# Key biases 384 columns wide over stored zeros, circuit operations joined, experts four batches at a time, slot outputs turned on the chip

## The diff under test

1. Key bias: each unit's block of key biases is taken relative to the value beyond the clip on its far side (the near blocks now use a score product that holds that value), so that part of it is zero. It is computed, copied and stored with 384 columns (256 in the first and last block of queries) where it had 512 (384). The store goes along the diagonal (row pitch 513 numbers, starting one further in each row) into DRAM that four DMAs fill with zeros in the embed block; the read is straight. The key table grows from 516 to 768 columns per head.
2. Circuit: operations of one level whose operands and results stand at equal steps are joined into one instruction over 2 or more 128x64 tiles; the sines and cosines lie tile by tile. The padded features are set and copied on GpSimd.
3. Experts: four batches are worked at once in 4 rounds, on 128 partitions where one batch had 32; normalising is shared with GpSimd; the programs of this block are written out, not looped.
4. Mix: the experts' outputs are computed as columns, copied, transposed by TensorE and kept in SBUF; the store to DRAM and the load back are gone. Mixing uses 32 rows per batch.

Cut to its core:

```diff
@@ circuit @@
+def circuit_batches(steps, levels, ends, first, place):
+    ...
+        for k in sorted(range(len(row)), key=lambda k: -row[k][4]):
+            n = row[k][4]
+            cost = (0.16 + 0.067 * n, 0.22 + 0.13 * n)
+            e = 0 if time[0] + cost[0] <= time[1] + cost[1] else 1
+            engines[k] = e
+            time[e] += cost[e]
...
-                for i in ids_[len(ids_) - n:]:
-                    circuit_step(pool, i).then_inc(s_lvl[1], 1)
+                for part in mine:
+                    circuit_step(pool, part).then_inc(s_lvl[1], 1)
...
+            sp.wait_ge(s_zero, 1)
+            for ib in range(IB):
+                at = 2 * P if ib < IB // 2 else 0
+                sp.dma_start(dram["ubD"][ib].rearrange("a k p c -> p (a k) c")[:, :, at:at + P],
+                             zero[:, None, :].to_broadcast([P, B, P])).then_inc(s_zd, 16)
@@ attention @@
         def columns(ib):
-            return slice(P if ib == 0 else 0, UC - P if ib == IB - 1 else UC)
+            return slice(0, 2 * P if ib in (0, IB - 1) else BAND)
...
             def write_key_bias(g):
-                sp.dma_start(dram["ubD"][ib, k].rearrange("k p c -> p k c")[:, :, cols],
-                             UK[:, g % UR, :, cols]).then_inc(s_uw[g % UR], 16)
+                at = bass.AP(tensor=dram["ubD"].tensor,
+                             offset=(ib * (UB // UG) + k) * UG * P * UC + (1 - P if ib == 1 else 1),
+                             ap=[[UC + 1, P], [P * UC, UG], [1, cols.stop]])
+                sp.dma_start(at, UK[:, g % UR, :, cols]).then_inc(s_uw[g % UR], 16)
...
             def read_key_bias(g):
                 at = bass.AP(tensor=dram["ubD"].tensor,
-                             offset=(ib * (UB // UG) + k) * UG * P * UC + P - 1 + rel * P,
-                             ap=[[UC - 1, P], [P * UC, UG], [1, w]])
+                             offset=(ib * (UB // UG) + k) * UG * P * UC + rel * P,
+                             ap=[[UC, P], [P * UC, UG], [1, w]])
...
                 return pe.matmul(out[:, cols], FX[0:KF, at:at + P],
-                                 TK[:, bass.ds(h, 1), cols.start + 2:cols.stop + 2]...)
+                                 TK[:, bass.ds(h, 1), c0:c0 + cols.stop]...)
@@ experts @@
-            batches(pe, U, [(3, turn_both), (1, logits), (0, turn_x), (1, turn_logits), (3, sum_slots)])
+            for g in range(G + 1):
+                if g < G:
+                    for k in range(GB):
+                        turn_x(g, k)
+                if g:
+                    turn_both(g - 1)
+                if g < G:
+                    ...
+                    logits(g)
+                if g:
+                    sum_slots(g - 1)
+                if g < G:
+                    turn_logits(g)
+                if g:
+                    turn_slots(g - 1)
...
+                    for k in range(GB):
+                        mm = pe.matmul(pL[NS * k:NS * (k + 1), :], SP[:, c, :], XT[:, g % 2, k, c, :], ...)
@@ mix @@
-            sp.wait_ge(s_yc, EXP // 2)
-            sp.dma_start(dram["yD"].rearrange("e p b d -> (p b) e d"), YS[:]).then_inc(s_yd, 16)
-            sp.wait_ge(s_yd, 16)
-            ...
+            for c in range(KC):
+                for e in range(EXP):
+                    mm = pe.matmul(pM[0:96, COLS + c, e * 64:(e + 1) * 64], Wu[:, e, c * 96:(c + 1) * 96],
+                                   HG[:, e, :], start=True, stop=True, skip_group_check=True)
+                mm.then_inc(s_t, 1)
+            ...
+                        mm = pe.transpose(pM[:, ROWS[half], at:at + 96], YT[:, c, GB * g:GB * (g + 1)]...)
+            ...
+                        pe.matmul(pM[:, at, (i % 2) * D:(i % 2 + 1) * D],
+                                  CTA[NS * k:NS * (k + 1), g, i * P:(i + 1) * P], YG[NS * k:NS * (k + 1), g, :], ...)
```

More of the change, by code:

```diff
@@ L1 @@
+import itertools
 import math
@@ L36 @@
 UC = 512
+BAND = 3 * P
+KT = 2 * BAND
 UG = 2
@@ L39 @@
 EPS_LN, EPS_L2 = 1e-5, 1e-6
-HI, MID, LO = range(3)
+HI, HI_NEAR, LO_NEAR, LO = range(4)
 GROUPS = ((0, 0, 3), (1, 24, 2), (2, 40, 1))
@@ L140, in circuit_plan @@
     ex = [chain((q, q + 1), xs) for q in range(n - 1)] + [chain((0, 1, n - 1), xs)]
+    assert all(e[0] == 1 for e in ez + ex)
+    edges = [[emit("mult", ("e", name, q), ends[q][1]) for q in range(n)] for name, ends in (("c", ez), ("s", ex))]
     level = []
@@ L155, in circuit_plan @@
     for v, ids in enumerate(levels):
-        free += sorted(place[i] for i in place if until[i] == v - 1 and i not in ends)
         for i in ids:
[L158 to L162, removed]
+            until[i] = v
+            for x in steps[i][1:]:
+                if x[0] == "t":
+                    until[x[1]] = v
+    for i in ends:
+        until[i] = len(levels)
@@ new lines, in at, with ways, steps_between @@
+    def at(x):
+        return pos[x[1]] if x[0] == "t" else place(x)
+    def ways(i):
+        a, b = at(steps[i][1]), at(steps[i][2])
+        return ((a, b),) if steps[i][0] == "subtract" or a == b else ((a, b), (b, a))
+    def steps_between(left):
+        for i in left:
+            a = ways(i)[0]
+            for j in left:
+                if i != j:
+                    for b in ways(j):
+                        d = (b[0] - a[0], b[1] - a[1])
+                        if d[0] >= 0 and d[1] >= 0:
+                            yield i, j, a, b, d
@@ new lines, in longest @@
+    def longest(left):
+        where = {}
+        for i in left:
+            for w in ways(i):
+                where.setdefault(w, i)
+        best = None
+        for i, j, a, b, d in steps_between(left):
+            chain = [i, j]
+            while True:
+                b = (b[0] + d[0], b[1] + d[1])
+                k = where.get(b)
+                if k is None or k in chain:
+                    break
+                chain.append(k)
+            if len(chain) > 2 and (best is None or len(chain) > len(best[0])):
+                best = (chain, a, ((d, len(chain)),))
+        return best
@@ new lines, in square @@
+    def square(left):
+        kinds = {}
+        for i, j, a, _, d in steps_between(left):
+            kinds.setdefault(d, []).append((i, j, a))
+        for d, found in sorted(kinds.items(), key=lambda x: -len(x[1])):
+            for (i, j, a), (k, m, b) in itertools.combinations(found, 2):
+                e = (b[0] - a[0], b[1] - a[1])
+                if len({i, j, k, m}) == 4:
+                    if e[0] >= 0 and e[1] >= 0:
+                        return [i, j, k, m], a, ((e, 2), (d, 2))
+                    if e[0] <= 0 and e[1] <= 0:
+                        return [k, m, i, j], b, (((-e[0], -e[1]), 2), (d, 2))
+        for d, found in sorted(kinds.items()):
+            i, j, a = found[0]
+            return [i, j], a, ((d, 2),)
+        return None
@@ new lines, in circuit_batches @@
+    for v, ids in enumerate(levels):
+        for s in [s for s, i in held.items() if until[i] < v]:
+            del held[s]
+        row, groups = [], []
+        for op in ("mult", "add", "subtract"):
+            left = [i for i in ids if steps[i][0] == op]
+            for find in (longest, square):
+                got = find(left)
+                while got:
+                    groups.append((op, *got))
+                    left = [i for i in left if i not in got[0]]
+                    got = find(left)
+            groups += [(op, [i], ways(i)[0], ()) for i in left]
+        for op, members, start, dims in groups:
+            s = first
+            while any(s + k in held for k in range(len(members))):
+                s += 1
+            for k, i in enumerate(members):
+                pos[i], held[s + k] = s + k, i
+            width = max(width, s + len(members))
+            row.append((op, s, start, dims, len(members)))
+        time = [0.0, 0.0]
+        engines = {}
+        for k in sorted(range(len(row)), key=lambda k: -row[k][4]):
[4 more added lines that the diff above has]
+            time[e] += cost[e]
+        batches_.append([(*g, engines[k]) for k, g in enumerate(row)])
@@ L286, in _ @@
                 ).then_inc(s_par[t // (NT // AQ)], 16)
+            pool.memset(FZ[:], 0.0).then_inc(s_fz, 1)
             pool.wait_ge(s_sin, 2 * AQ)
             by_vector, by_pool = FIRST, 0
-            for ids_ in levels:
-                n = pool_share(ids_)
-                if n:
+            for row in plan:
+                mine = [part for part in row if part[-1] == 1]
+                if mine:
                     pool.wait_ge(s_lvl[0], by_vector)
@@ L337, in _ @@
             for m in range(KC):
[L338 to L343, removed]
+                for e, r in ((0, 0), (1, NR - 1)):
+                    step(dve.tensor_copy(K3[:, m, e, :], WT[:, 1, m, :]))
+                    step(dve.tensor_tensor(K3[:, m, e, 7:8], K3[:, m, e, 7:8], RT[:, 0, m, r:r + 1], ALU.add))
+                for t in range(2):
                     step(dve.tensor_tensor(
@@ L407, in _ @@
```

(130 more changed lines are left out.)

528 lines of the change are left out of this document (263 added, 265 removed).

## The computation

```python
h = tok(x)                       # 16 x 512 tokens, 192 wide
h = h + attn(layernorm(h))       # 12 heads of 16
h = h + ffn(layernorm(h))        # soft mixture of 8 experts x 4 slots

def tok(ids):                    # 6 qubits, 3 layers of RY, RZ and CNOTs
    return circuit_expvals(quantum_params[ids]) @ post_w.T + post_b

def attn(x):
    ids = clip(i - j, -127, 127) + 127            # relative distance of query i and key j
    scores = einsum('bhid,bhjd->bhij', q, k)
    scores += einsum('bhid,ijhd->bhij', q, pos_k[ids])   # pos_k = rel_table @ Wpk + bpk
    scores += einsum('ijhd,bhjd->bhij', pos_q[ids], k)   # pos_q = rel_table @ Wpq + bpq
    return einsum('bhij,bhjd->bhid', softmax(scores / sqrt(48)), v) @ Wo + bo

def ffn(X):
    logits = einsum('bmd,dnp->bmnp', l2norm(X), l2norm(slot_params) * scale)
    D, C = softmax(logits, axis=tokens), softmax(logits, axis=slots)
    X_tilde = einsum('bmd,bmnp->bnpd', l2norm(X), D)
    Y = gelu(X_tilde @ W_down + b_down) @ W_up + b_up
    return einsum('bnpd,bmnp->bmd', Y, C)
```

## Baseline

| stretch, us | what runs | PE busy | DVE busy | granted clock | DMA share |
|---|---|---|---|---|---|
| 0 to 90 | weights, gather of angles | 27.62 | 38.13 | 1.00 | 0.21 |
| 110 to 140 | circuit | 0.00 | 29.90 | 1.00 | 0.00 |
| 140 to 170 | circuit | 0.00 | 29.86 | 1.00 | 0.00 |
| 170 to 200 | circuit's end, layernorm | 3.17 | 29.43 | 1.00 | 0.00 |
| 260 to 280 | key tables | 3.26 | 16.95 | 0.50 | 0.98 |
| 700 to 900 | attention | 188.35 | 137.89 | 0.97 | 0.87 |
| 1600 to 1620 | residual | 20.00 | 12.29 | 0.50 | 0.23 |
| 1680 to 1700 | experts | 20.00 | 7.92 | 0.50 | 0.01 |
| 1720 to 1740 | experts | 20.00 | 13.89 | 1.00 | 0.00 |
| 1800 to 1817 | mix, output | 12.83 | 10.51 | 0.94 | 0.94 |

### Its profile

One profiled execution on the slowest core, in us unless ns is written; L12 is line 12 of the kernel. 1 busy time (PEld: TensorE's weight loads), 2 busy tenths in 40 slices (PEclk: granted clock), 3 DMA queues, 4 the chain that ended last, 5 costly groups with the idle time before them and its releaser, 6 DMA issues. The chain is left out here.

```text
span 1817.4 us, 53718 instructions
## 1 busy us (share of the span) xinstructions
PE 1447.6 (80%) x17336; PEld 1108.9 (61%) x17336; DVE 1195.2 (66%) x3140; ACT 920.3 (51%) x1750; POOL 990.0 (54%) x1092
## 2 busy tenths in 40 slices
PE   5000434499999999898989989999989989597996
PEld 3000221277778777786868767777868767474666
DVE  1699874467767767676767757676767767455543
ACT  0000363166767767575757757676757734322330
POOL 7756131066766757566656756666666767701220
PEclk9999855599999999999999989999999999855777
DMA  2100079989988979797988979898988941110006
GB/s 48 35 0 1 6 194 314 365 272 299 297 290 261 325 245 320 241 305 264 296 283 270 318 237 315 251 302 277 287 289 258 322 144 41 38 56 8 1 0 182
DMA packets 269472, 375.22 MB, mean 206 GB/s; under 512 B 28316, under 2 KB 213668, under 8 KB 264542
## 3 DMA queue, kind: packets, MB, share of 16 engines
q1 hardware_dynamic: 267234, 371.19, 63.9%
q0 software_dynamic: 2048, 1.18, 0.5%
HBM read 175.00 MB, written 197.22 MB: 205 GB/s over the span
## 5 line engine op out<-in xcount | busy, mean ns | idle before, releaser
L1011 POOL TENSOR_TENSOR X<-X,mx 128x512 f32<-128x512 f32 x768 | 793.9, 1040 | 482.5 <-DVE mx L1140 482.0
L1072 ACT ACTIVATE UK<-UP 128x512 f32<-128x512 f32 (+1 forms) x688 | 375.0, 545 | 352.5 <-PE UP L1163 350.7
L1078 ACT ACTIVATE PT<-TU 128x512 f32<-128x512 f32 x768 | 457.9, 596 | 70.8 <-PE TU L1200 67.9
L1200 PE MATMUL TU<-ident,X 128*128 128x128 f32 x3072 | 472.4, 276 | 2.7 <-POOL X L1011 1.4
L1200 PEld LDWEIGHTS TU<-ident,X 128*128 128x128 f32 x3072 | 382.8, 142 | 51.1 <-POOL X L1011 10.1
L1140 DVE CUSTOM_DVE_ANT_1 X<-SC,XQ 128x512 f32<-128x512 f32 x384 | 262.6, 685 | 191.3 <-PE SC L1191 181.6
L1102 DVE TENSOR_TENSOR XQ<-BI,XQ 128x512 f32<-128x512 f32 x480 | 331.7, 691 | 82.0 <-PE BI L1175 45.3
L1191 PE MATMUL SC<-FX,gB 96*128 96x256 bf16 (+2 forms) x1536 | 307.4, 282 | 51.2 <-issue 44.7
L1140 DVE CUSTOM_DVE_ANT_0 X<-SC,XQ 128x512 f32<-128x512 f32 x384 | 260.5, 685 | 97.4 <-PE SC L1191 93.4
L1175 PE MATMUL BI<-FX,TT 96*128 96x64 bf16 (+1 forms) x4608 | 302.1, 220 | 25.7 <-DVE XQ L1102 22.3
L1175 PEld LDWEIGHTS BI<-FX,TT 96*128 96x128 bf16 x4608 | 239.8, 107 | 91.0 <-DVE XQ L1102 68.1
(11 more groups left out here) (227 smaller groups left out, 1148.7 us busy)
## 6 DMA issues: line engine op xcount, KB each, us to landing
ubD_scratch<-UK SPq DMA_DIRECT2D x192, 512.0 KB, 6.5
ubD_scratch<-UK SPq DMA_DIRECT2D x192, 384.0 KB, 6.1
XQ<-ubD_scratch SPq DMA_DIRECT2D x192, 384.0 KB, 6.5
XQ<-ubD_scratch SPq DMA_DIRECT2D x192, 256.0 KB, 4.9
gB<-gD_scratch SPq DMA_DIRECT2D x96, 192.0 KB
gB<-gD_scratch SPq DMA_DIRECT2D x96, 128.0 KB
gD_scratch<-gparts SPq DMA_DIRECT2D x48, 192.0 KB, 2.9
gB<-gD_scratch SPq DMA_DIRECT2D x96, 64.0 KB
```

Of the source, the lines that this page charges most:

```text
L1011: pool.tensor_tensor(X[:, s % XR, :], X[:, s % XR, :], mx[:, s % XR:s % XR + 1].to_broadcast([P, S]), ALU.subtract).then_inc(s_sh, 1)
L1072: act.activation(UK[:, v // UG % UR, v % UG, cols], UP[:, cols], ACT.Copy).then_inc(s_uc, 1)
L1078: act.activation(PT[:, u % PR, :], TU[:, u % TB_, :], ACT.Exp, scale=SCALE).then_inc(s_ex, 1)
L1200: mm = pe.transpose(TU[:, u % TB_, jb * P:(jb + 1) * P], X[:, u % XR, jb * P:(jb + 1) * P], ident[:])
```

## On the chip

Run time went down by 6.4%.

The changed kernel takes 1696.5 us (median of 4 runs, 1691.25 to 1699.54) against 1811.38 us before: a ratio of 0.9359, 95% interval 0.9319 to 0.9399. The profiled execution took 1691.25 us, with a span of 1689.4 us, so the two traces lie 128.0 us apart.

A forecast was written before the change was run, and what follows sets the result against it. Four successive stages' gains add, with VectorE bounding the circuit and TensorE the attention and experts: 1808 - 50 (circuit) - 3 (features) - 37 (attention) - 25 (experts) - 8 (mix) + 5 (table, zeros) = 1690 us, range 1645 to 1740.

The forecast's parts named there:

- The circuit: 50 us forecast: Circuit: most of an operation's 277 ns is a fixed cost, so joining tiles takes about 50 us off some 100 us.
- The experts: 25 us forecast: Experts: four batches side by side cut logits and slot sums by some 50 us; half clock, fill and drain leave 25 us.
- the half clock and the longer fill and drain of four rounds: Experts: part of the stage at half clock, and longer fill and drain on one chain, reduce some 50 us to 25 us.
- The loop over heads: 37 us forecast: Attention: TensorE sets the pace; some 688 key bias products each lose 128 columns, 54 ns, together 37 us.
- The smaller stores and copies: Attention: ScalarE's shorter copies and the smaller stores are off the path; no gain was counted for them.
- The rival, diagonal stores that slow the DMA engines: Attention: diagonal stores make DMA engines the bound, a tenth on 1200 us, about 1840 us; a slower kernel got 0.04.
- Features, tables and mix: Padded features on GpSimd save some 3 us; wider key table and zeros cost perhaps 5 us; mix saves 8 us.

## Review

### Why the total was right, and three of its terms were not

The forecast was 1690 us (1645 to 1740), as a sum of stages; the measured 1696.5 us lies in it. The main cause of the 115 us is that the change shortened four stages that follow one another. By the traces, which lie 128.0 us apart: the experts gave 48.7 us, the loop over heads 36.0 (some 13 of them scatter, if the whole excess over the medians' 115 us lies there), the circuit 25.0, the mix 10.2, the first key biases, the residual and the features together 13.1, and the wider key table took 5.0 back. That the total came out is in good part luck: the circuit gave half of what was forecast and the experts twice, 25 us too little and 24 too much.

- **The circuit: 50 us forecast, 25.0 measured.** The forecast took most of the 277 ns of an operation on one 128x64 tile for a fixed cost, which joining tiles would save. That step failed. While GpSimd works beside it, a joined VectorE operation takes 270 ns for one tile, 437 for two and 757 for four: a fixed part of some 110 ns, and 160 ns for each tile. More than half of the price of a further tile is GpSimd's presence. With all of the circuit on VectorE the same instructions took 215, 281 and 417 ns, some 70 ns for each further tile and a fixed part of about 150, and the circuit ended 7.1 us earlier than with help. So the step holds for VectorE alone, and not beside GpSimd. The 277 ns were also read too high: they are durations that overlap, and the 109 operations kept VectorE busy for 24.6 us, 226 ns each. The Trainium skill, SBUF — State Buffer, section SBUF: two separate sides, says that a VectorE operation with two SBUF inputs and a GpSimd operation that reads SBUF exclude each other from a shared pair of ports. The direction agrees here (437 against 281 ns); how long each single instruction is held, no run here shows. Joining itself is worth 18.0 us: with nothing joined the circuit's result reached TensorE at 189.8 in place of 171.8 us.

- **The experts: 25 us forecast, 48.7 measured.** The cause was right and two sizes were off. Logits (the scores of tokens against slots) and slot sums were to lose some 50 us of TensorE, and lost 52.8 (41.2 to 12.8, and 31.2 to 6.8 us). TensorE lost 63.0 us in all, as the transposes of logits and of the softmax weights are also fewer and larger. And what takes a part of that back, the half clock and the longer fill and drain of four rounds, was put at some 25 us (50 less the 25 forecast), where TensorE's idle time grew by only 14.3 us (6.2 to 20.5). The granted clock in the stage was 0.79 where it had been 0.73; what part of the 63.0 us that gave, no run tells apart. That running side by side does it, and not the smaller number of rounds alone, is shown for the logits: with each batch's product spread over all columns of TensorE, at the same four rounds, they took 32.5 for 12.8 us, the stage 15.0 us more and the kernel 1713.2 us. With the slot sums issued batch by batch these took 16.9 for 6.8 us and the stage 10.4 us more. The Trainium skill, TensorEngine Tiling (Array Packing), section Theoretical Speedup, gives up to 4 times for dimensions of 32 or less; here it is 2.5 times (32.5 to 12.8 us). For the rest of the 48.7 us the two traces speak, no run.

- **The loop over heads: 37 us forecast, 36.0 between the traces, but about 23 by the medians, and the reason was wrong in part.** The forecast let each of 688 units (a unit is 128 queries of one batch) lose the 54 ns of its narrower product, because TensorE was busy 188 of 200 us and so set the pace. The products did lose some 50 ns. But that TensorE sets the pace holds in only a part of the units. In 40 of a head's 64 units VectorE also adds the query's bias, and there it can go from sum to maximum to add to the next sum with no wait for data named. In the regular fours (one unit without an add, three with one) the unit without an add and the one after it lost 0.05 us each, and the other two stayed at 1.41 us: 6.14 to 6.03 us for four, where 0.21 us were forecast. Over 172 fours that would be 19 us (an estimate from these steps; three fifths of the units stand in such fours). With the wide products put back the fours took 6.14 us again and the kernel 1707.6 us, 11 us more and not 37; with half of VectorE's adds left out and all products kept, they took 5.79 us and the kernel 1658.6 us, 38 us less. A mean busy share of 94% for TensorE and 69% for VectorE hid that. The smaller stores and copies gave nothing in the fours; what they gave elsewhere, if anything, is inside the scatter of the loop and stays open.

- **The rival, diagonal stores that slow the DMA engines, did not come.** The stores' median from issue to landing went from 6.5 to 6.0 us for the large ones and from 6.1 to 5.4 for the small, and the DMA share in the attention from 0.87 to 0.83. At the same size, 384 KB, a straight store took 6.1 us before and a diagonal one 6.0 us after. The bytes fell more than the share, from 281 to 247 GB/s between 700 and 900 us, so a byte took some 8% more of the DMA engines' time; it did not make them the bound.

- **Features, tables and mix were sized well:** 3.4 us for 3, 5.0 back for 5, 10.2 for 8. Not in the sum were 5.4 us of the first key biases, where all 80 products and copies are shorter, and 4.3 us between the attention and the experts. There GpSimd no longer clears a buffer for 10.3 us; that this is the cause, no run shows.

### What to carry to other kernels

Divide a loop's steps by kind before naming what bounds it: an engine that is 69% busy on the mean can hold half of the steps, and a saving elsewhere then counts only in the others. Steps that repeat in a fixed pattern can be compared between kernels to a hundredth of a microsecond, where the loop as a whole scatters by 14 us. Before sharing elementwise work with GpSimd, compare the duration of the same VectorE operation with GpSimd busy and idle; a fixed cost taken from operations of one size is not a fixed cost until a second size has been seen. Small products that fill 32 columns can gain much by standing side by side, 2.5 times here; try the order in the queue as well, since it moved one such group by 10.1 us and another not at all.

### What the runs showed of the hardware

VectorE's two-input operations slow while GpSimd computes: 215 to 270 ns on 128x64 tiles, 281 to 437 ns on 128x128, 417 to 757 ns on 128x256, so that a second engine with 57 us of work made the circuit 7 us longer, not shorter.

Once a head TensorE stands idle with no producer named, and the granted clock falls with it. In the changed kernel eight such stands of 3.2 to 5.8 us lie between 490 and 1300 us; this one, of 3.69 us, ends at 801.98 us:

```profile
core 0: us, PE busy (x) PEld busy (x) DVE busy (x) ACT busy (x) POOL busy (x), PEclk, DMA share, GB/s
795.00:800.00 5.00, 3.26 (x39) 2.48 (x36) 3.68 (x9) 2.56 (x5) 3.12 (x3) 0.98 1.04 341
800.00:805.00 5.00, 3.02 (x35) 2.40 (x39) 0.70 (x2) 0.98 (x2) 1.04 (x1) 0.50 0.51 177
805.00:810.00 5.00, 4.96 (x56) 3.92 (x49) 3.12 (x7) 2.63 (x6) 2.08 (x2) 0.83 0.36 96
810.00:815.00 5.00, 4.98 (x78) 4.26 (x76) 3.67 (x11) 3.43 (x8) 3.36 (x4) 1.00 0.65 172
```

The granted clock is 0.50, which is 1.2 GHz, in the 5 us in which the idle time ends, and 1.00 from 810 us on. A pair of score products took 0.61 us right after the stand and 0.40 us at 807.25 us. The nine longest idle times of this kind in the loop add up to 44.7 us before and to 35.1 to 43.9 us in the seven kernels after. They come once a head before and after the change, so no part of the gain is ascribed to them here; whether they make the scatter of 14 us between equal loops was not tried.
